# First stage: four weight chunks loaded elsewhere, two transposes earlier, masked products and low parts interleaved

### What does this kernel compute?

```python
def _L0_attn_ref(x, w1, w2, b2, sparse_mask):
    attn = jnp.einsum('ds,td->st', w1, w2) * sparse_mask
    y = jnp.einsum('bds,st->bdt', x, attn) + b2
    return jax.nn.gelu(y, approximate=False)
...
x = x + _L0_attn_ref(_layernorm(x), L0_attn_w1, L0_attn_w2, L0_attn_b2, L0_attn_sparse_mask)
x = x + _L0_xattn_ref(_layernorm(x), ctx_4096, ctx_4096, mask_BxSxS2_ff0, wq, wk, wv, wo, 0)
x = x + _L0_ffn_ref(_layernorm(x), w1q, a1, b1, w3q, a3, b3, w2q, a2, b2)
```

### What does the change do?

The four places of `stg` take weight chunks 0 to 3 as before; chunks 4 to 7 get places of their own, `first_w`, where the context's high part lies later, and their loads are issued without a wait, ahead of the constants and of x. The loads of x, b2 and the sparse mask are put in another order. TensorE transposes blocks 0 and 1 between the third and the last quarter of the weight product; then it mixes blocks 0 and 1 together, quarter by quarter, with the transposes of block 2 after the second quarter. VectorE makes all weight low parts before the first statistics of x, and takes masked products, low parts, transposed blocks' low parts and norms in turn. The context's first half, the first keys' and queries' weights and the context's second half come in a new order and at other points, and the first projections are spread over blocks 5 and 7 to 10, where before they stood at 7 to 10.

```diff
         stg = sb(r2, "stg", [P, RING, 512])
+        r3 = ExitStack()
+        first_w = sb(r3, "first_w", [P, CH_A - RING, 512])
+        r3.close()
         cT_h = sb(r2, "cT_h", [P, KC, TOK], F32R)
...
+            if RING <= c < CH_A:
+                return first_w[:, c - RING, :]
             src = stg[:, c % RING, :]
+            c = stream_of(c)
             if c >= CH0 and place_of(c)[1][0] == "v":
...
-        early_tiles = {B - 1: [0], B: [1, 2], B + 1: [3, 4], B + 2: [5, 6]}
-        PRE = 4
+        early_tiles = {5: [0], 7: [1], 8: [2], 9: [3, 4], 10: [5, 6]}
+        chunks_by = {0: 1, 1: 2, 2: 4, 3: 5, 4: 7, 5: 9, 6: 11, 7: 13, 8: 15, 9: 17, 10: CH_CTX + CH_EVEN}
...
-            rest, steps = CH0 + CH_EVEN - CH_A - PRE, B + LAG - 1
-            return range(CH_A + PRE + rest * min(b, steps) // steps,
-                         CH_A + PRE + rest * min(b + 1, steps) // steps)
+            return range(CH_A + chunks_by.get(b - 1, 0), CH_A + chunks_by[b])
+        early_order = ([CH_A + 2 * k for k in range(KC)] + [CH0 + e for e in range(TE)]
+                       + [CH_A + 2 * k + 1 for k in range(KC)])
+        def stream_of(c):
+            return early_order[c - CH_A] if CH_A <= c < CH0 + TE else c
+        def weights_place(half, e):
+            if half == 0:
+                return KC + e + 1
+            if half == 1:
+                return CH_CTX + TE
+            return first_chunk(half // 2) + e - CH_A + 1
+        powers_1 = [(0, 2), (2, 1), (3, 1), (4, 2), (6, 2)]
+        POWS = len(powers_1) + B
...
+            def load_x(b):
+                sp.dma_start(xres[:, b, :], x[b]).then_inc(in_x[b], 16)
...
                 load_chunk(c)
+            for c in range(RING, CH_A):
+                sp.dma_start(chunk_src(c), stream[c]).then_inc(in_w[c - RING], 16)
             sp.dma_start(cst[:], consts).then_inc(in_cst, 16)
-            for b in range(2):
-                sp.dma_start(xres[:, b, :], x[b]).then_inc(in_x[b], 16)
-            for c in range(RING, CH_A):
+            load_x(0)
+            load_x(1)
+            sp.dma_start(b2_raw[:], b2).then_inc(in_b2, 16)
+            load_x(2)
+            sp.dma_start(spm[:], spmask.rearrange("(m p) t -> p m t", p=P)).then_inc(in_spm, 16)
+            for b in range(3, B):
+                load_x(b)
+            for c in range(CH_A, CH_A + RING):
                 load_chunk(c)
-            sp.dma_start(b2_raw[:], b2).then_inc(in_b2, 16)
-            for b in range(2, 4):
-                sp.dma_start(xres[:, b, :], x[b]).then_inc(in_x[b], 16)
-            sp.dma_start(spm[:], spmask.rearrange("(m p) t -> p m t", p=P)).then_inc(in_spm, 16)
-            for b in range(4, B):
-                sp.dma_start(xres[:, b, :], x[b]).then_inc(in_x[b], 16)
             sp.dma_start(maskq[:], mask.rearrange("b q k -> q b k")).then_inc(in_mask, 16)
...
-            for k in range(KC):
+            def weight_product(k):
                 pe.wait_ge(chunk_hi, 2 * k + 2)
...
+            def mix(b, k):
+                cols = slice(b * S, (b + 1) * S)
+                three(pe, ps[:, 6 + b % 2, :], xT_h[:, k, cols], xT_l[:, k, cols],
+                      at_h[:, k, :], at_l[:, k, :], k == 0, False)
+            def mix_bias(b):
+                pe.matmul(ps[:, 6 + b % 2, :], ones[:], b2_s[:], start=False, stop=True).then_inc(ymm, 1)
+            def mix_all(b):
+                pe.wait_ge(tr_lo, place_a[1, b] + 1)
+                pe.wait_ge(gel, b - 1)
+                for k in range(KC):
+                    mix(b, k)
+                mix_bias(b)
+            for k in range(KC - 1):
+                weight_product(k)
             pe.wait_ge(in_cst, 16)
...
             transpose_a(1, 1)
-            for b in range(B + LAG):
-                if 0 < b and b + 2 < B:
+            weight_product(KC - 1)
+            for k in range(KC):
+                pe.wait_ge(at_lod, k + 1)
+                for b in range(2):
+                    if k == 0:
+                        pe.wait_ge(tr_lo, place_a[1, b] + 1)
+                    mix(b, k)
+                if k == 1:
+                    transpose_a(1, 2)
+            pe.wait_ge(b2_lo, 1)
+            pe.wait_ge(b2_rest, 1)
+            mix_bias(0)
+            mix_bias(1)
+            transpose_a(1, 3)
+            mix_all(2)
+            transpose_a(1, 4)
+            for b in range(3, B + LAG):
+                if b + 2 < B:
                     transpose_a(1, b + 2)
-                if b >= LAG:
-                    transpose_a(2, b - LAG)
+                transpose_a(2, b - LAG)
                 if b < B:
-                    pe.wait_ge(tr_lo, place_a[1, b] + 1)
-                    if b >= 2:
-                        pe.wait_ge(gel, b - 1)
-                    cols = slice(b * S, (b + 1) * S)
-                    for k in range(KC):
-                        if b == 0:
-                            pe.wait_ge(at_lod, k + 1)
-                        three(pe, ps[:, 6 + b % 2, :], xT_h[:, k, cols], xT_l[:, k, cols],
-                              at_h[:, k, :], at_l[:, k, :], k == 0, False)
-                    if b == 0:
-                        pe.wait_ge(b2_lo, 1)
-                        pe.wait_ge(b2_rest, 1)
-                    pe.matmul(ps[:, 6 + b % 2, :], ones[:], b2_s[:], start=False, stop=True)\
-                      .then_inc(ymm, 1)
-                if b == 0:
-                    transpose_a(1, 2)
+                    mix_all(b)
                 for t in early_tiles.get(b, []):
...
+            def gelu(b):
+                act.wait_ge(ymm, b + 1)
+                if b >= 2:
+                    act.wait_ge(x1d, b - 1)
+                act.activation(yb[:, b % 2, :], ps[:, 6 + b % 2, :], ACT.Gelu).then_inc(gel, 1)
             split_a(1, 0)
             split_a(1, 1)
-            for c in range(CH_A, CH_A + PRE):
+            for m in range(KC):
+                split_at(m)
+            split_a(1, 2)
+            for c in early_chunks(0):
                 chunk(c)
-            for b in range(B + LAG):
+            gelu(0)
+            split_a(1, 3)
+            gelu(1)
+            for c in early_chunks(1):
+                chunk(c)
+            for c in early_chunks(2):
+                chunk(c)
+            gelu(2)
+            split_a(1, 4)
+            for b in range(3, B + LAG):
                 if b + 2 < B:
                     split_a(1, b + 2)
-                if b >= LAG:
-                    split_a(2, b - LAG)
+                split_a(2, b - LAG)
                 for c in early_chunks(b):
...
                 if b < B:
-                    act.wait_ge(ymm, b + 1)
-                    if b >= 2:
-                        act.wait_ge(x1d, b - 1)
-                    act.activation(yb[:, b % 2, :], ps[:, 6 + b % 2, :], ACT.Gelu).then_inc(gel, 1)
+                    gelu(b)
...
+            def mask_product(m):
+                dve.wait_ge(wprod, m + 1)
+                dve.tensor_tensor(atf[:, m, :], ps[:, m, :], spm[:, m, :], ALU.mult).then_inc(attd, 1)
+            def split_at(m):
+                dve.wait_ge(at_hid, m + 1)
+                dve.tensor_tensor(at_l[:, m, :], atf[:, m, :], f(at_h[:, m, :]), ALU.subtract)\
+                   .then_inc(at_lod, 1)
+            def stats_x(b):
+                dve.wait_ge(in_x[b], 16)
+                norm_stats(0, b)
...
-                dve.tensor_tensor(lo, stg[:, c % RING, :], f(hi), ALU.subtract).then_inc(wlo, 1)
-                if c in (3, 4):
-                    dve.wait_ge(in_x[c - 3], 16)
-                    norm_stats(0, c - 3)
+                dve.tensor_tensor(lo, chunk_src(c), f(hi), ALU.subtract).then_inc(wlo, 1)
+            stats_x(0)
+            stats_x(1)
             norm_a(1, 0)
             norm_a(1, 1)
-            for b in range(2, 4):
-                dve.wait_ge(in_x[b], 16)
-                norm_stats(0, b)
+            stats_x(2)
+            split_a(1, 0)
+            dve.wait_ge(in_spm, 16)
+            mask_product(0)
+            mask_product(1)
+            split_at(0)
+            split_a(1, 1)
+            mask_product(2)
+            split_at(1)
+            norm_a(1, 2)
+            mask_product(3)
+            split_at(2)
+            split_at(3)
+            stats_x(3)
             dve.wait_ge(b2_hi, 1)
...
                .then_inc(b2_lo, 1)
-            dve.wait_ge(in_spm, 16)
-            for m in range(KC):
-                dve.wait_ge(wprod, m + 1)
-                dve.tensor_tensor(atf[:, m, :], ps[:, m, :], spm[:, m, :], ALU.mult).then_inc(attd, 1)
-            for m in range(KC):
-                dve.wait_ge(at_hid, m + 1)
-                dve.tensor_tensor(at_l[:, m, :], atf[:, m, :], f(at_h[:, m, :]), ALU.subtract)\
-                   .then_inc(at_lod, 1)
-                if m == 1:
-                    split_a(1, 0)
-            norm_a(1, 2)
-            split_a(1, 1)
+            split_a(1, 2)
+            norm_a(1, 3)
+            stats_x(4)
+            stats_x(5)
+            split_a(1, 3)
```

(83 more changed lines are left out.)

### Where does the old version spend its time?

How to read it: one execution, slowest core, us unless ns; L and a number is a source line. 1 busy time by engine, 2 the same in 40 slices (tenths; PEclk the granted TensorE clock), 3 DMA queues, 4 the chain that set the end, 5 groups by cost and what they waited for, 6 DMA issues and landing times. The chain is left out here.

```text
span 727.4 us, 11828 instructions
## 1 busy us (share of the span) xinstructions
PE 703.5 (97%) x3642; PEld 586.0 (81%) x3642; DVE 503.0 (69%) x1303; ACT 301.4 (41%) x902; POOL 350.9 (48%) x299
## 2 busy tenths in 40 slices
PE   7799999999999999999999999999999999989997
PEld 6577888888888888888888888888888887766674
DVE  5877766666666566667656666666666668999865
ACT  4553234343544343534344434344424436735431
POOL 0698634353546243546443426465343433656533
PEclk9999999999999999999999999999999999999999
DMA  8623111011111100101110001021100007000011
GB/s 269 207 87 88 43 32 30 31 43 30 45 45 43 30 29 29 43 29 44 51 50 15 30 28 43 29 73 43 30 30 15 1 1 198 2 0 1 0 59 58
DMA packets 19630, 35.50 MB, mean 49 GB/s; under 512 B 2635, under 2 KB 3659, under 8 KB 19587
## 3 DMA queue, kind: packets, MB, share of 16 engines
q1 hardware_dynamic: 19587, 35.01, 16.1%
HBM read 32.91 MB, written 2.10 MB: 48 GB/s over the span
## 5 line engine op out<-in xcount | busy, mean ns | idle before, releaser
L1249 POOL TENSOR_TENSOR pr<-pr,rc 128x512 f32<-128x512 f32 x64 | 66.6, 1041 | 293.9 <-DVE rc L1071 293.9
L743 ACT CAST pT_h<-ps 128x512 fp32r<-128x512 f32 x64 | 37.6, 587 | 242.2 <-PE ps L527 242.2
L1012 DVE TENSOR_TENSOR pT_l<-ps,pT_h 128x512 fp32r<-128x512 f32 x64 | 44.2, 691 | 101.6 <-ACT pT_h L743 101.6
L259 PE MATMUL ps<-wo_h,o_h 128*128 128x512 f32 x256 | 105.8, 413 | 2.5 <-DVE o_l L1035 2.2
L1220 POOL TENSOR_TENSOR qr<-qr,rot 128x512 f32<-128x512 f32 x80 | 102.5, 1288 | 9.8 <-DVE rot L961 9.8
L259 PE MATMUL ps<-xT_h,wq_h 128*128 128x512 f32 x256 | 104.1, 407 | 0.8 <-DVE rot L961 0.6
L781 ACT ACTIVATE pr<-pr,nmx 128x128 f32<-128x128 f32 x256 | 99.7, 392 | 12.1 <-DVE nmx L1052 12.1
L261 PE MATMUL ps<-wo_h,o_l 128*128 128x512 f32 x256 | 100.7, 393 | 0.0
L261 PE MATMUL ps<-xT_h,wq_l 128*128 128x512 f32 x256 | 100.2, 391 | 0.0
L260 PE MATMUL ps<-wo_l,o_h 128*128 128x512 f32 x256 | 100.2, 391 | 0.0
L260 PE MATMUL ps<-xT_l,wq_h 128*128 128x512 f32 x256 | 99.7, 390 | 0.0
(11 more groups left out here) (160 smaller groups left out, 1523.2 us busy)
## 6 DMA issues: line engine op xcount, KB each, us to landing
stg<-in_stream SPq DMA_DIRECT2D x96, 256.0 KB, 2.6
xres<-in_x SPq DMA_DIRECT2D x8, 256.0 KB, 7.4
out<-ost SPq DMA_DIRECT2D x8, 256.0 KB, 2.2
spm<-in_spmask SPq DMA_DIRECT2D x1, 1024.0 KB, 8.3
g_raw<-in_w1q SPq DMA_DIRECT2D x1, 688.0 KB, 4.4
g_raw<-in_w3q SPq DMA_DIRECT2D x1, 688.0 KB, 7.7
bg_raw<-in_bg_rows SPq DMA_DIRECT2D x1, 516.0 KB, 8.9
bu_raw<-in_bu_rows SPq DMA_DIRECT2D x1, 516.0 KB, 11.9
```

The lines of the kernel that those rows point to most:

```text
L259: pe.matmul(dst, a_hi, b_hi, start=first, stop=False)
L1012: dve.tensor_tensor(pT_l[:], ps[:, 4, :], f(pT_h[:]), ALU.subtract).then_inc(pT_lod, 1)
L1249: pool.tensor_tensor(pr[:, n % 2], pr[:, n % 2], rc[:, n % 2, :].rearrange("p (h a) -> p h a", a=1) .to_broadcast([P, HG, P]), ALU.mult).t ...
```

### How long did it take before?

| what | before |
|---|---|
| median of three runs | 728.28 us (727.79 to 728.47) |
| the profiled execution's own time | 729.62 us |
| span in its profile | 727.4 us |
| mean granted TensorE clock, as a share of full speed | 0.993 |
| TensorE matmuls busy | 703.5 us, 97% of the span |
| VectorE, GpSimd, ScalarE busy | 503.0, 350.9, 301.4 us |

### Faster or slower?

New time over old: 1.0031, so close to no change.

The changed kernel takes 730.82 us in the median (729.25 to 731.27), the kernel before, run beside it, 728.25 us (727.79 to 729.02): a ratio of 1.0031, 95% interval 1.0021 to 1.0042. It is slower by about 2.6 us, where 4.9 us less had been forecast. The profiled execution took 731.27 us, its span is 729.5 us.

The account below looks back on a forecast made before the run. TensorE, busy for 97% of the span, was taken to bound the kernel. The terms 1.5 + 2.0 + 1.2 + 1.0 - 0.8 gave 4.9 us less, 723.4 us, between 720.0 and 727.0.

Parts of the forecast that it names:

- The waits that would go: TensorE's waits in the first stage, before the last weight quarter and the first mixing matmul: 1.5 and 2.0 us to be gained.
- The wait of 1.49 us: TensorE's wait for the low parts of the last weight quarter; with chunks in places of their own, 1.5 us gained.
- that of 3.57 us: TensorE's wait before the first mixing matmul; with transposed blocks ready early and masked products alternating, an estimated 2.0 us gained.
- The early transposes: Transposes ahead of the last weight quarter; x lands behind all eight chunks, so they may hold TensorE for 0.8 us.
- one for one: What TensorE, busy for 97% of the span, idles in the first stage should come off the end almost fully.
- The term of the wrong sign: First-stage waits for normalised blocks, 3.4 us: 1.0 us gained by fewer GpSimd context chunks and a projection filling block 5.
- The half clock: First eight mixing matmuls start 0.43 us apart instead of 0.23, some 1.6 us; a shorter wait should spare 1.2 us.
- The way to the other side: Late x makes transposes in the first stage hold TensorE 4 us or more, eating all gains: 730 us; slower given 0.05.
- Its second half: In the case of late x, later blocks wait for VectorE and GpSimd as long as they did before.

### Why was the prediction wrong?

**The main cause.** VectorE sets when the fourth mix, the mixing of block 3, can start, and the change gives it no less to do. In both kernels 58 VectorE operations stand ahead of the normalisation of the second norm's block 0, whose transposes TensorE takes ahead of the fourth mix. From 10 us on VectorE is busy for 24.1 of the 26.8 us up to that operation in the changed kernel, and for 23.8 of 27.5 before. So the operand was ready at 37.4 and 39.1 us in two traces of the changed kernel and at 38.1 and 35.8 before, no earlier in the mean, while TensorE was done with the third mix 5.1 us earlier in the mean. It waited 0.67, 3.87 and 0.46 us, and its clock fell to half behind that. From the bias matmul that ends the third mix to the one that ends the fourth it took 12.2 and 12.7 us instead of 3.97 and 3.95: 8.5 us lost, against 5.1 gained ahead of it and 0.6 behind it, 2.8 us in sum where the medians differ by 2.6. With the first norm's statistics of blocks 3 to 7 taken over 16 of 512 features, which takes 2.8 us of work from VectorE and moves nothing, the time fell by 3.0 us, to 727.79, although the clock fell to half there as well. That shows VectorE's work as the limit of the changed kernel; the same cut was not made in the kernel before.

**Why slower and not merely the same.** The 2.8 us can also be divided at the operand. It comes 1.3 us later in the mean of two traces, less than the 2 us by which either kernel's start varies with the landing of the first loads. From its end to the first slot of the attention loop the kernel before takes 48.4 and 48.3 us, the changed one 49.6 and 50.1, and the changed one with matmuls of zeros put into TensorE's longest wait, which kept the clock up, 49.1 in its one trace. So 0.5 to 1.0 us of the loss is put down to the half clock, and the cause of the other 0.7 stays open. Whether x, loaded ahead of the last weight chunks as before, would bring the operand earlier was not tried.

**The waits that would go did go.** The wait of 1.49 us ahead of the last weight quarter vanished, and that of 3.57 us ahead of the first mix fell to 0.18. The early transposes held TensorE for 0.35 to 0.61 us in the two traces, where 0.8 had been put. By the third mix the lead was more than the 3.9 us that these terms and the half clock promised: 7.1 us in the first pair of profiles, 5.1 in the mean of two, with 0.4 us of it for transposes that were only moved behind that mix.

**The step that failed: one for one.** The prediction took every microsecond that TensorE idles less at the start as one off the end, because TensorE is busy for 97% of the span. That share is a mean over the span. In the stretch of 20 to 40 us of the kernel before, TensorE was busy 6.4 and 8.4 of 10 us and VectorE 9.0 and 8.5, a row that was not weighed.

**The term of the wrong sign.** Of 3.4 us of waits for normalised blocks, 1.0 was counted as gained, since GpSimd does fewer context chunks ahead of each residual and a projection fills a gap. These waits grew to 8.2 us, 0.35 of them ahead of the early transposes. GpSimd's queue was not what they hung on: in the changed kernel GpSimd stood idle for 2.4 us twice in that stretch, waiting for VectorE's statistics. What its work cost VectorE lies elsewhere: the norms of blocks 3 and 4 took 1.30 and 1.50 us beside GpSimd's operations, where a norm takes 0.54 alone.

**The half clock.** Sparing 1.2 us of slow matmuls was one of the terms. The granted clock, 0.83 in the stretch of 20 to 30 us before, is 1.00 there now; but it is 0.72 from 30 to 40 and 0.94 from 40 to 50, behind a wait of 3.87 us where before it fell behind one of 3.57. With zero matmuls in that wait the clock stayed at full speed, and the fourth bias followed its operand by 3.3 us instead of 5.1 and 5.6. So this term was not gained, but moved one step on. The Trainium skill tells in "TensorE: Matmul & The Clock Gate", "What's actually happening", that the gate is set by how busy TensorE has been lately; these rows agree.

**The way to the other side.** It was given as x landing so late that the early transposes hold TensorE for 4 us. That did not happen (0.35 and 0.61 us). When the first loads land does count, but through VectorE: in the second trace of the changed kernel the first statistics of x began 1.8 us later than in the first, and the second norm's block 0 was ready 1.7 us later. Its second half, later blocks waiting for VectorE as long as they did, was nearer to the cause, but was tied to the wrong condition.

**What order could mend.** Normalising block 5 earlier changed nothing (730.59 us): the wait moved whole to the next operand, 5.43 us. Normalising block 5 earlier and moving the statistics of blocks 6 and 7 behind the second norm's block 0 gave 0.9 us at most (729.94), as three norms were then drawn out beside GpSimd. Letting the second norm's transposes wait behind the mix made it slower, 734.4 us with the earlier norm and 735.05 without. Whether a better order keeps the whole lead was not tried. Nor is it settled what the half clock costs over the whole program: the kernel with the zero matmuls took 732.26 us, with two waits of 1.06 and 0.84 us in the attention loop that the changed kernel does not have and no run explains.

### What carries over to other kernels?

A wait taken from the busiest engine is worth something only up to the next operand that another engine makes; so look, in the very stretch, at how busy the maker of that operand is, and count what stands ahead of it in its queue before and after the change. If that list is the same and the maker is nearly full, the lead turns into a longer wait, and a wait of some microseconds can cost a second time through TensorE's clock.

### What was not expected of the hardware?

VectorE's norm of a block (a tensor by two columns of scalars, 128x512 in float32) takes 0.54 us alone and up to 1.50 beside a GpSimd operation: in the changed kernel the one that began at 29.82 ended at 31.32, 0.30 us after the GpSimd residual that ran from 29.74 to 31.02; in another run one ended 0.29 us after a GpSimd subtraction. VectorE's low part that began at 34.70, beside a GpSimd residual, kept its 0.68 us. The Trainium skill, "SBUF — State Buffer", section "SBUF: two separate sides", says that the two engines share a pair of ports as an exclusive lock that is held for a whole instruction; these ends agree with it.

Fourteen small matmuls added ahead of the attention loop went with two waits of TensorE for its own issue, 1.06 and 0.84 us, at turns of that loop some 200 and 350 us later; no run shows why.
